# Two running sums of the softmax denominators on POOL, and a new place for the experts' token weights

## What was changed

Each unit's probabilities go by turns to two sums, `acc` for its half and the new `acc_odd`, which all units share. The first add of each sum takes two tiles of probabilities, (0, 1) and (2, 3); each later add takes one tile and waits for the add two before it; the fifteenth adds `acc_odd` to `acc`. The count of adds stays 15. ACT's wait for a free buffer of `probs` follows the new order. The buffer `token_weights` (16 KB in each partition) is gone, and the token weights of the eight experts are put in the parity 0 parts of `q_hi`, `q_lo`, `k_hi` and `k_swap_hi`, which hold the even heads' queries and keys.

```diff
-        token_weights = sb("token_weights", [P, EXPERTS, BANK])
...
         acc = sb("acc", [P, 2, HALF])
+        acc_odd = sb("acc_odd", [P, HALF])
...
+        ADDS = TILES - 1
+
         def adds(kt):
 
-            return max(1, kt)
+
+            return kt // 2 + 1 if kt < 4 else kt - 1
...
-        token_weight = [token_weights[:, e, :] for e in range(EXPERTS)]
+
+        token_weight = [buf[:, 0, i * BANK:(i + 1) * BANK].bitcast(F32) for buf in (q_hi, q_lo, k_hi, k_swap_hi)
+                        for i in (0, 1)]
...
-                                    act.wait_ge(added, unit * (TILES - 1) + (adds(old % TILES)
-                                                - (TILES - 1 if old < 0 else 0)))
+                                    act.wait_ge(added, unit * ADDS + (adds(old % TILES) - (ADDS if old < 0 else 0)))
...
-            def add_tile(unit, half, kt):
-
-                pool.wait_ge(exped, unit * TILES + (kt + 1))
-                total = acc[:, half, :]
-                if kt > 1:
-                    pool.wait_ge(added, unit * (TILES - 1) + (kt - 1))
-                pool.tensor_tensor(total, total if kt > 1 else probs[:, 0, :], probs[:, kt % PROBS, :],
-                                   ALU.add).then_inc(added, 1)
+            def add(unit, half, n):
+
+                even, odd = acc[:, half, :], acc_odd[:, :]
+                total = even if n % 2 == 1 else odd
+                if n == ADDS:
+
+                    pool.wait_ge(added, unit * ADDS + (n - 1))
+                    pool.tensor_tensor(even, even, odd, ALU.add).then_inc(added, 1)
+                elif n <= 2:
+
+                    kt = 2 * n - 2
+                    pool.wait_ge(exped, unit * TILES + (kt + 2))
+                    if n == 2 and unit > 0:
+
+                        pool.wait_ge(added, unit * ADDS)
+                    pool.tensor_tensor(total, probs[:, kt, :], probs[:, kt + 1, :], ALU.add).then_inc(added, 1)
+                else:
+                    kt = n + 1
+                    pool.wait_ge(exped, unit * TILES + (kt + 1))
+
+                    pool.wait_ge(added, unit * ADDS + (n - 2))
+                    pool.tensor_tensor(total, total, probs[:, kt % PROBS, :], ALU.add).then_inc(added, 1)
```

More of the change, by code:

```diff
@@ L552, in ffn_dve @@
             dve.wait_ge(pv_done, (UNITS - 1) * PAIRS + 5)
-            dve.wait_ge(added, (UNITS - 1) * (TILES - 1) + 9)
+            dve.wait_ge(added, (UNITS - 1) * ADDS + adds(9))
             for m in range(ITEMS):
@@ L874, in _ @@
                                    ALU.subtract, ALU.mult).then_inc(normed_pool, 1)
-            def add_tile(unit, half, kt):
-                pool.wait_ge(exped, unit * TILES + (kt + 1))
-                total = acc[:, half, :]
-                if kt > 1:
-                    pool.wait_ge(added, unit * (TILES - 1) + (kt - 1))
-                pool.tensor_tensor(total, total if kt > 1 else probs[:, 0, :], probs[:, kt % PROBS, :],
-                                   ALU.add).then_inc(added, 1)
+            def add(unit, half, n):
[15 more added lines that the diff above has]
+                    pool.tensor_tensor(total, total, probs[:, kt % PROBS, :], ALU.add).then_inc(added, 1)
             def body(t):
                 for p, half, head, unit, plan in units(t):
-                    for kt in range(1, TILES):
-                        add_tile(unit, half, kt)
+                    for n in range(1, ADDS + 1):
+                        add(unit, half, n)
             pairs_of_heads(body)
@@ L1243, in sum_unit @@
                 pe.wait_ge(job_free, job.earlier)
-                pe.wait_ge(added, unit_done * (TILES - 1) + (TILES - 1))
+                pe.wait_ge(added, unit_done * ADDS + ADDS)
                 for b in range(2):
```

## What the kernel has to compute

```python
xq = jnp.einsum('bsh,oh->bso', x, wq)      # xk, xv alike
xq = xq.reshape(bsz, N_HEADS, seqlen, HEAD_DIM)   # a view: a head is 128 tokens x 16 chunks
scores = jnp.einsum('bhid,bhjd->bhij', xq, xk) * SCALE
scores = jax.nn.softmax(scores, axis=-1)
out = jnp.einsum('bhij,bhjd->bhid', scores, xv)
...
routed = xf[tok_idx] * scores_sorted[:, None]
h = jax.nn.silu(routed @ w1[e].T) * (routed @ w3[e].T)
out_r = (h @ w2[e].T) * scores_sorted[:, None]
```

## Where the time went without the edit

| | before |
|---|---|
| time, median of 3 runs (lowest to highest) | 1365.89 us (1364.41 to 1366.45) |
| profiled execution, its own time | 1366.34 us |
| profiled execution, its span | 1364.5 us |
| PE busy | 1317.0 us (97%) |
| DVE busy | 898.9 us (66%) |
| ACT busy | 865.0 us (63%) |
| POOL busy | 1188.7 us (87%) |
| chain that ended last | PE 56%, POOL 35%, DVE 4% |

### Its profile

One profiled execution on the slowest core, in us unless ns is written; L12 is line 12 of the kernel. 1 busy time (PEld: TensorE's weight loads), 2 busy tenths in 40 slices (PEclk: granted clock), 3 DMA queues, 4 the chain that ended last, 5 costly groups with the idle time before them and its releaser, 6 DMA issues.

```text
span 1364.5 us, 22029 instructions
## 1 busy us (share of the span) xinstructions
PE 1317.0 (97%) x8714; PEld 695.4 (51%) x8714; DVE 898.9 (66%) x1024; ACT 865.0 (63%) x1052; POOL 1188.7 (87%) x537
## 2 busy tenths in 40 slices
PE   7999999999999999999999999999999999989998
PEld 5554545454554545454545545454545445454565
DVE  6766667666766676676766666666767666735755
ACT  6666766666766667666677666666666666665331
POOL 2499999999999999999999999999999999989443
PEclk8899999999999999999999999999999999999999
DMA  7010202020100202020201002020202001002232
GB/s 203 10 38 1 47 1 47 2 47 1 45 3 2 46 2 47 1 48 1 47 1 32 17 1 46 2 47 2 47 1 47 1 13 36 1 1 63 63 99 57
DMA packets 31960, 41.53 MB, mean 30 GB/s; under 512 B 4298, under 2 KB 15186, under 8 KB 31858
## 3 DMA queue, kind: packets, MB, share of 16 engines
q1 hardware_dynamic: 31714, 40.13, 11.9%
q10 hardware_dynamic: 144, 0.00, 0.0%
HBM read 13.70 MB, written 1.11 MB: 11 GB/s over the span
## 4 chain that ended last, share of the span: by engine, by line
PE 56%; POOL 35%; DVE 4%; issue 3%; ACT 1%; DMA 0%; POOLq 0%; SPq 0%; ACTq 0%; DVEq 0%
POOL acc L882 35%; PE ps L1234 19%; PE ps L1157 7%; PE ps L1210 5%; PE ps L1216 5%; PE ps L1213 5%; PE ps L1134 2%; PE ps L457 2%; PE ps L443 2%; PE ps L458 2%; PE ps L1260 2%; PE ps L1247 1%; DVE peak_parts L955 1%; PE ps L1138 1%; ACT probs L812 1%
## 5 line engine op out<-in xcount | busy, mean ns | idle before, releaser
L882 POOL TENSOR_TENSOR acc<-acc,probs 128x1024 f32<-128x1024 f32 x448 | 1069.5, 2387 | 71.2 <-ACT probs L812 6.8
L812 ACT ACTIVATE probs<-ps 128x1024 f32<-128x1024 f32 x512 | 498.6, 1031 | 80.6 <-PE ps L1216 76.1
L955 DVE TENSOR_REDUCE peak_parts<-ps 128x2 f32<-128x1024 f32 x297 | 362.3, 1223 | 250.2 <-PE ps L1157 248.6
L1234 PE MATMUL ps<-probs,v_sb 128*64 128x512 f32 x2048 | 525.6, 608 | 0.0
L753 ACT COPY peak_copy<-ps 128x1024 f32<-128x1024 f32 x215 | 218.5, 1016 | 276.1 <-PE ps L1157 198.5
L965 DVE TENSOR_REDUCE peak_parts<-peak_copy 128x2 f32<-128x1024 f32 x215 | 260.6, 1212 | 34.1 <-ACT peak_copy L753 34.1
L1234 PEld LDWEIGHTS ps<-probs,v_sb 128*64 128x64 f32 x2048 | 125.0, 136 | 156.9 <-issue 117.7
L1210 PE MATMUL ps<-q_hi,d_hi 64*128 64x512 f32 x512 | 202.6, 396 | 1.2 <-ACT probs L812 1.2
L1210 PE MATMUL ps<-q_hi,d_swap_hi 64*128 64x512 f32 x512 | 202.4, 395 | 0.0
L1216 PE MATMUL ps<-q_hi,d_lo 64*128 64x512 f32 x512 | 201.4, 393 | 0.0
L1216 PE MATMUL ps<-q_hi,d_swap_lo 64*128 64x512 f32 x512 | 201.4, 393 | 0.0
(11 more groups left out here) (149 smaller groups left out, 1250.0 us busy)
## 6 DMA issues: line engine op xcount, KB each, us to landing
k_swap_hi<-k_hi SPq DMA_DIRECT2D x64, 128.0 KB, 2.3
d_swap_hi<-d_hi SPq DMA_DIRECT2D x64, 128.0 KB, 2.3
d_swap_lo<-d_lo SPq DMA_DIRECT2D x64, 128.0 KB, 2.3
token_weights<-weights_dram SPq DMA_DIRECT2D x32, 256.0 KB, 3.1
probs<-in_L_ffn_w_dram SPq DMA_DIRECT2D x2, 512.0 KB, 5.6
shifts<-shift_sb SPq DMA_DIRECT2D x64, 2.0 KB
out_dram<-probs SPq DMA_DIRECT2D x4, 256.0 KB, 3.0
x_in<-in_L_attn_x_dram SPq DMA_DIRECT2D x1, 960.0 KB, 9.0
```

Of the source, the lines that this page charges most:

```text
L812: act.activation(probs[:, kt % PROBS, :], ps[:, 2 * place:2 * place + 2, :].rearrange("p a b -> p (a b)"), ACT.Exp, scale=SCALE).then_inc( ...
L882: pool.tensor_tensor(total, total if kt > 1 else probs[:, 0, :], probs[:, kt % PROBS, :], ALU.add).then_inc(added, 1)
L955: dve.tensor_reduce(peak_parts[:, :, i // STRETCHES, i % STRETCHES], ps[:, bank:bank + 2, :], AX.X, ALU.max).then_inc(peak_free, 1)
L1234: mm = pe.matmul(ps[at:at + HEAD_DIM, PV_BANK, :], v_sb[:, p, chunk_of(kt) * HEAD_DIM:(chunk_of(kt) + 1) * HEAD_DIM], probs[:, kt % PROBS, ...
```

## Timing with the edit

New time over old: 0.978, so faster.

The changed kernel took 1334.48 us (median of 4 runs, 1333.82 to 1334.94), against 1365.15 us (1362.61 to 1366.45) for the kernel before in the same session. The ratio is 0.978, with a 95% interval of 0.9765 to 0.9796, so 30.7 us went. The profiled executions' spans are 1332.3 and 1364.5 us, 32.2 us apart.

The account below looks back on a forecast made before the run. It took POOL to bound attention before the change and TensorE, barely, after it. From 1365.9 us it took off 46.8 (waits 23.3, clock 23.5) and added 3 for small waits: 1322 us, range 1312 to 1340.

Parts of the forecast that it names:

- clock term: TensorE in attention: a lower granted clock after each of 14 waits for the sum costs 1.7 us, 23.5 us in all.
- POOL set the pace before: In attention before the change, POOL sets the pace: 37.8 us a unit, 2.52 us for each of 15 adds.
- The gap goes: POOL's adds in attention lose the 0.14 us between them, except two a unit, so a unit needs 36.0 us.
- TensorE becomes the slower of the two: In attention after the change, TensorE needs 36.3 us a unit against POOL's 36.0 us, so it is barely slower.
- Small waits of TensorE for the merge, 3 us: In attention the merge comes one add later behind the last probabilities, so small waits remain, some 3 us in all.
- The way to a slower kernel: POOL's gaps stay at any wait and the merge delays 14 half-0 sums by 2.5 us: 1401 us; chance of slower 0.02.

## Review

### Why the prediction was right, and its clock term too large

**The main cause.** The kernel became 30.7 us faster (1365.15 to 1334.48 us) because POOL's adds no longer each wait for the one just before. Their step from start to start fell from 2.52 to 2.34 us, so POOL, which had set the pace of attention, now needs less time for a unit than TensorE, and TensorE's 14 waits for the sum, 23.3 us, are gone. With the two sums kept and that one wait put back, the kernel took 1364.08 us; with the old single sum and the wait kept, but 14 of a unit's 15 adds shortened by 64 of their 1024 columns, it took 1333.07 us; with only the token weights moved, 1364.32 us.

**POOL set the pace before: right.** The forecast took a unit as 15 adds at 2.52 us, 37.8 us. In the trace 14 of them come every 2.52 us or so and the unit's first one after 2.30 us, 37.70 us in one unit (first adds at 429.69 and 467.39 us), so POOL fills the whole distance between units. With TensorE's sum over the partitions asked for one place later the time stayed at 1365.12 us, and the 15 waits for it came to 25.6 us, no less than the 23.3 us before. So the waits were the sign of POOL's pace and not of a bad place.

**The gap goes: right, with its size and its count slightly off.** The forecast took the gap of 0.14 us between one add's end and the next one's start as the gain per add. The steps in the trace are 0.18 us shorter, since a free add starts 0.04 us before the record of the last one ends. The forecast also let two adds of a unit keep the gap. Only the merge does (2.47 us behind the add before it); a unit's second add waits for the merge before it, which is two adds back. So POOL's own need, worked out from these steps, is 14 x 2.34 + 2.47 = 35.2 us and not 36.0. It did not matter, as TensorE was the limit by then. The Trainium skill, in "Perfetto Trace Analysis", section "GPSIMD Engine Instruction", says to time such instructions by the spacing of their starts and not by their reported duration; the trace agrees, with durations of 2.37 to 2.40 us at a spacing of 2.34 us. The Trainium skill, in "GPSIMD Engine Reference", section "2.1 Instruction dispatch", says that each core of POOL begins its share of the next instruction when its own share of the last is done, while a wait on the semaphore is met only at full completion. The overlap without the wait and the gap with it look like that; which part of the 0.18 us is which, no run here shows.

**TensorE becomes the slower of the two: right.** With 12 of a unit's 15 adds cut by a quarter of their columns on top of the change, the kernel took 1333.2 us, the same as the change alone within the intervals. The forecast had the two engines 0.3 us apart in a unit; by the steps above they are about 1.6 us apart (35.2 and 36.8 us).

**Small waits of TensorE for the merge, 3 us: did not come.** TensorE has no wait for the sum left, though the merge comes one add later behind the last probabilities.

**The clock term: the step that missed.** The forecast said that each of the 14 waits costs 1.7 us more than itself, because the granted clock was 0.57 for 3.9 us after the one that was looked at, and made 23.5 us of it. But the lower clock followed only 2 of the 14 waits. TensorE's timeline of the kernel before, the matmuls that ended three of the 14 waits (start us, us, what, idle before):

```profile
278.82 1.08 PE L1247 MATMUL ps<-acc,ones 128*64 128x512 f32 x4 [1.89 <-POOL acc L882]
...
429.89 1.47 PE L1247 MATMUL ps<-acc,ones 128*64 128x512 f32 x4 [1.95 <-POOL acc L882]
...
1108.88 1.21 PE L1247 MATMUL ps<-acc,ones 128*64 128x512 f32 x4 [2.00 <-POOL acc L882]
```

The windows of 4 us behind those three, in the same order (granted clock third from the end):

```profile
278.82:282.82 4.00, 4.00 (x26) 2.04 (x28) 2.59 (x3) 1.59 (x2) 3.86 (x2) 1.00 0.00 0
429.89:433.89 4.00, 4.00 (x12) 1.49 (x14) 2.50 (x3) 0.06 (x1) 3.86 (x2) 0.57 0.00 0
1108.88:1112.88 4.00, 4.00 (x14) 1.62 (x16) 2.59 (x3) 0.31 (x1) 3.86 (x2) 0.60 0.00 0
```

Behind the other 11 the granted clock was 1.00 too. In the last head of the kernel before, where other waits stand, two stretches more ran lower (0.66 in the 5 us from 1204 and from 1225 us); after the change the windows from 51 to 1190 us and from 1190 to 1260 us both had 1.00. Four falls at 1.7 us are 6.8 us, in place of 23.5.

The forecast also left out a small term: without any fall of the clock, a head with a wait kept TensorE busy 0.22 us longer than one without (73.68 against 73.46 us), which is 3.1 us for 14 waits. So the term should have read 23.3 + 6.8 + 3.1 = 33.2 us in place of 46.8; the two spans lie 32.2 us apart. Three of the four falls lie between the first adds of the first and the last unit, so TensorE's own need is 37.79 - (23.3 + 5.1 + 3.1) / 31 = 36.77 us a unit; the changed kernel's units come every 36.82 us, and the forecast had 36.3 us. The mean granted clock over the whole span, 0.989 before and 0.995 after, bounds what all falls together can have cost. The clock lost 0.011 x 1364.5 = 15.0 us before and 0.005 x 1332.3 = 6.7 us after, 8.3 us apart, part of it in the stage ahead of attention. That is a third of the 23.5 us.

The clock term alone made the forecast of 1322 us too low by 23.5 - 6.8 = 16.7 us. Two small misses went the other way, the 3 us of waits that did not come and the 3.1 us left out. That they took some 6 us of the error back is luck.

**The way to a slower kernel: did not come.** It needed the gap to belong to any wait. An add that waits for something long done showed no gap, as the two multiplications in the experts' part, done in 2.50 us against 1.28 for one, had promised. The adds of the kernel before showed it as well: a unit's first add, which waits for no earlier add, started 2.30 us after the one before it, and the second 2.50 us after the first.

### What to carry to other kernels

When an engine adds into one sum with nothing but waits on its own last result, count its step from start to start, not its busy time: here 0.18 us of 2.52 us an add was dependency, and two sums by turns took it out with no instruction more. It pays only until the next engine is the limit, so work out that engine's own need first; here 13 of 15 adds lost the wait for the one just before, and of 13 x 0.18 = 2.3 us a unit the kernel got 0.97 us (37.79 to 36.82). And before a cost seen behind one wait is multiplied by the number of waits, look behind several of them.

### What the runs showed of the hardware

- A rest of TensorE of about 2 us may or may not be followed by half clock. Rests of 1.95 and 2.00 us in the kernel before and one of 1.93 us with the token weights moved alone were, while rests of 1.95 and 2.00 us in that latter kernel and of 2.02 us with the sum one place later were not; the four rests of 2.40 to 2.53 us for a sum, in three of the kernels, and all 14 rests of about 3.48 us for DVE's scaling with the sum two places later, were. The lower of TensorE's two levels is 1.2 GHz against 2.4 GHz, the 0.50 of the rows. The Trainium skill, in "TensorE: Matmul & The Clock Gate", section "What's actually happening", says that how many matmuls run slow at a kernel's start varies from run to run. The traces here show a like spread behind rests: 2 of 14 rests for a sum were followed by the lower clock before the change, and 1 of 15 with the sum one place later.
- Behind a wait for the sum, a fall of the clock cost no time while POOL set the pace: in the kernel before, the two heads from 429.89 to 580.67 us, which begin with such a fall, took 150.78 us, and the two from 731.40 to 882.20 us without one 150.80 us. TensorE then only came less early to its next wait: the half-0 sum behind the fall, at about 505 us, has no wait at all. Over whole executions the time did go with the clock: of 32 executions of the kernel before, the three with a mean granted clock of 0.995 took 1361.8 to 1362.7 us and the four with 0.989 took 1365.5 to 1366.6 us; in which stage, no trace here shows.
- A wait costs TensorE a little more than its length even at full clock: 75.40 us for a head with a wait of 1.72 us, 73.46 us for a head without one, both at a granted clock of 1.00. What the 0.22 us beyond the wait are, no run here shows.
- Moving one job by two places cost 53 us (1418.21 us): the wait that it made was 3.5 us in 14 heads, 48.7 us in all, and the lower clock followed each of them.
